# Transposing attention probabilities by DVE blocks and transfers through DRAM instead of on TensorE

## The chip, the cores and the metric

The kernel runs on one core of a Trainium2 chip. Its time is the device time of one execution in microseconds (us). Engines are called as the profile calls them: PE is TensorE (matmuls), PEld its weight loads, DVE VectorE, ACT ScalarE, POOL GpSimd, and SP the engine that issues the DMAs.

## The reference

One transformer block on x of 8 batches x 512 tokens x 256, float32. Only the attention part is touched by the change:

```python
h = _layernorm(x) * (1 + ca) + sa
q = einsum('bsd,hed->bhse', h, W_Q); k = ...W_K; v = ...W_V      # 16 heads of 128
scores = einsum('bhse,bhme->bhsm', q, k) / sqrt(128)
scores = where(causal, -1e9, scores)
pattern = softmax(scores, axis=-1)
z = einsum('bhsm,bhme->bhse', pattern, v)
x = x + ga * einsum('bhse,hde->bsd', z, W_O)
```

Behind it stands a second layer (gating over experts, gated feed-forward, a shared expert), which stays as it is.

## The kernel before

**Products in two parts.** Every float32 operand of a product is held as a rounded part (`_hi`) and the rest (`_lo`). `split_product` makes each product of three matmuls (hi by hi, and the two mixed ones). The rounded part is made by ACT, the rest by a subtraction on DVE or POOL.

**A step is a head.** There are 8 x 16 = 128 steps, each a head of a batch. `walk` runs the same `step` function on each engine's own instruction stream, and only semaphores hold the streams together. Since the causal mask leaves only the blocks on and under the diagonal, the 512 x 512 scores of a head are four row tiles of 128 rows with 128, 256, 384 and 512 columns: 1280 columns in all, ten blocks of 128 x 128.

On PE a step i does, in this order: the scores of head i, the weighted values of head i-1 (probabilities times v), queries and keys of head i+1, the projection of head i-1 by W_O, every second step the values of the next two heads, and at its end `transposes(i)`: ten 128 x 128 transposes (L707) of the probabilities of head i by matmuls with the identity, into PSUM. They are needed since the weighted values want keys on the partitions.

The others work beside it. DVE masks each row tile and takes its minimum (L531, scores are negated), ACT takes the exponential with its row sum (L384), DVE the reciprocal (L538, L542), and POOL scales three row tiles (L305), DVE the fourth (L545). After the transposes ACT rounds the transposed probabilities out of PSUM (L400) and DVE takes the rests (L561). In between ACT and DVE do the same rounding and rest for q and k (L354, L470), z (L426, L512) and v (L393, L557). POOL also splits the weights of the head after the next (`stage_weights`, L288 and L290).

**What sets the order.** Each engine runs its stream in the order written. `walk` keeps most steps in hardware loops of two heads. Once a batch DVE measures and centers the next batch's input (L451 to L462), splits it (L196), and multiplies the attention output by its gate (L519). SP moves the 512 KB of a batch's input and output once a batch.

Of the kernel before, what the change touches and what calls it, by code (L numbers as in the profile page):

```python
# [34 lines left out]
S_BANK = ({1: 0, 0: 2, 2: 2, 3: 1}, {1: 4, 0: 5, 2: 5, 3: 3})  # L35
S_COL = {1: 0, 0: 0, 2: P, 3: 0}
S_ORDER = (1, 0, 2, 3)
Z_BANK = (3, 1)
QK_BANK = ((4, 5), (0, 2))
V_BANK = (0, 3)  # L40
T_BANK = ((1, 2, 0), (3, 4, 5))
ACC_BANK = 6

T_HOLDS = (((0, 0),), ((1, 0), (3, 3 * P)), ((2, 0),))
T_WIDTH = (4 * P, 4 * P, 2 * P)

J_ORDER = (0, 1, 3, 2)
PT_AT = {0: 0, 1: 4 * P, 3: 7 * P, 2: 8 * P}


def tile_at(i):

    return P * (i * (i + 1) // 2)

# [12 lines left out]
def attention_layer(nc, shared, x, wqk_d, wv_d, wo_d, c_d, wmod_d, up_d, small, x1):  # L67


    psum, stage, mod_t, gates, ident, xin, ht32, ht, xres, y, up_loaded, small_loaded, y_free = shared  # L70
# [5 lines left out]
    SW = tile_at(NT)  # L76
    HEADS = B * H
# [3 lines left out]
    CHUNK = H * D // CHUNKS  # L81

    with ExitStack() as ctx:
# [24 lines left out]
        probs = sb("probs", [P, 2, SW])  # L108
        pt = pair_of("pt", [P, SW])
        z = pair_of("z", [P, SEQ])  # L110
        neg_max = sb("neg_max", [P, 2, NT])
        row_sum = sb("row_sum", [P, 2, NT])
        inv_sum = sb("inv_sum", [P, 2, NT])

        act_c = sb("act_c", [P, DC, B])
        gates8 = sb("gates8", [B, 2 * D])
# [5 lines left out]

        gates8_parts = [part[0:B, :] for part in z]
# [20 lines left out]
        wv_hi = sem("wv_hi")  # L144
        wv_split = [sem(f"wv_split{k}") for k in range(CHUNKS)]
        wo_hi = sem("wo_hi")
# [22 lines left out]
        p_norm_last = sem("p_norm_last")  # L169
        t_psum = sem("t_psum")  # L170
        t_hi = sem("t_hi")
        t_split = sem("t_split")
# [4 lines left out]
        acc_zero = sem("acc_zero")  # L177
# [6 lines left out]
        pick = wo_flat[0][0:B, (CHUNKS - 1) * CHUNK:(CHUNKS - 1) * CHUNK + B * P].rearrange("b (n p) -> b n p", n=B)  # L184
        acc = psum[:, ACC_BANK:ACC_BANK + 2, :].rearrange("p k (t n) -> p (k t) n", t=2)

        def weights_lo(eng, k, hi, parts, split):

            eng.wait_ge(hi, k + 1)
# [3 lines left out]
        def ht_split_lo(eng, b, c):  # L193

            alone(eng, ht_hi, b + 1)
            eng.tensor_tensor(ht[1][:, c, :], ht32[:, c, :], ht[0][:, c, :], ALU.subtract).then_inc(ht_split, 1)  # L196


        def walk(eng, step, batch_begin, last_begin, tail):

            step(0, 0, 0, 0, first=True)
            with eng.Fori(0, B - 1) as b:
                batch_begin(b)
                with eng.Fori(0, PAIRS - 2) as p:
                    step(b * H + p * 2 + 1, p * 2 + 1, 1, b)
                    step(b * H + p * 2 + 2, p * 2 + 2, 0, b, pair=p + 1)
                step(b * H + H - 3, H - 3, 1, b, measure=True)
                step(b * H + H - 2, H - 2, 0, b, pair=PAIRS - 1, center=True)  # L210
                step(b * H + H - 1, H - 1, 1, b, turn=True)
                step(b * H + H, 0, 0, b + 1, new=True)
            last_begin()
            with eng.Fori(0, PAIRS - 1) as p:
                step(p * 2 + (B - 1) * H + 1, p * 2 + 1, 1, B - 1)
                step(p * 2 + (B - 1) * H + 2, p * 2 + 2, 0, B - 1, pair=p + 1)
            step(HEADS - 1, H - 1, 1, B - 1, last=True)
            tail()
# [4 lines left out]
        def _(sp):  # L223
# [6 lines left out]
            sp.dma_start(stage[:, 0:CHUNK], wv_d[:, 0:CHUNK]).then_inc(wv_loaded[0], DMA_INC)  # L230
            for k in range(1, CHUNKS):
# [4 lines left out]
            sp.wait_ge(ln_psum, DC)  # L236
            sp.dma_start(xin[:], rows(x, 1)).then_inc(x_loaded, DMA_INC)

            sp.dma_start(xres[:], rows(x, 0)).then_inc(xres_loaded, DMA_INC)
            for k in range(CHUNKS):  # L240
                sp.wait_ge(wv_split[k], 1)
                sp.dma_start(stage[:, k * CHUNK:(k + 1) * CHUNK], wo_d[:, k * CHUNK:(k + 1) * CHUNK])\
                  .then_inc(wo_loaded[k], DMA_INC)
            for k in range(CHUNKS):
                sp.wait_ge(wo_split[k], 1)
            sp.dma_start(stage[:, 0:up_d.shape[1]], up_d).then_inc(up_loaded, DMA_INC)
            with sp.Fori(0, B - 2) as b:
                sp.wait_ge(ln_psum, b * DC + 2 * DC)
                sp.dma_start(xin[:], rows(x, b + 2)).then_inc(x_loaded, DMA_INC)
                sp.wait_ge(x1_ready, b + 1)  # L250
                sp.dma_start(rows(x1, b), y[:]).then_inc(y_free, DMA_INC)
                sp.dma_start(xres[:], rows(x, b + 1)).then_inc(xres_loaded, DMA_INC)

            sp.wait_ge(ln_psum, B * DC)
            sp.wait_ge(y_free, 2 * DMA_INC)
            sp.dma_start(xin[:], rows(x1, 0)).then_inc(x_loaded, DMA_INC)
            sp.wait_ge(x1_ready, B - 1)
            sp.dma_start(rows(x1, B - 2), y[:]).then_inc(y_free, DMA_INC)
            sp.dma_start(xres[:], rows(x, B - 1)).then_inc(xres_loaded, DMA_INC)
            for dst, src in small:  # L260
                sp.dma_start(dst, src).then_inc(small_loaded, DMA_INC)

            sp.wait_ge(x1_ready, B)
            sp.dma_start(rows(x1, B - 1), y[:]).then_inc(y_free, DMA_INC)

        @block.gpsimd
        def _(pool):
# [27 lines left out]
            ht_split_lo(pool, 0, 1)  # L295
            stage_weights(1, 1)

            def step(i, h, odd, b, pair=0, first=False, measure=False, center=False, turn=False,
                     new=False, last=False):
                if turn:  # L300
                    ht_split_lo(pool, b + 1, 1)
                alone(pool, sum_inv, i * 2 + 1)
                for t in S_ORDER[:-1]:
                    row = probs[:, odd, tile_at(t):tile_at(t + 1)]
                    pool.tensor_scalar(row, row, inv_sum[:, odd, t:t + 1], 1.0, ALU.mult, ALU.mult).then_inc(p_norm, 1)  # L305
                if new:

                    add_residual(b - 1)
                if first:
                    weights_lo(pool, 2, wv_hi, wv_flat, wv_split)  # L310
                    pool.wait_ge(wqk_rest_loaded, 2 * DMA_INC)
                if not last:
                    stage_weights(i + 2, 1 if turn else h + 2)
                if last:
                    ht_split_lo(pool, B, 1)
# [1005 lines left out]
```

## Time and profile before

| | |
|---|---|
| time, median of 3 runs (lowest, highest) | 1759.63 us (1759.57, 1761.87) |
| the profiled execution: its time, its span | 1760.62 us, 1758.1 us |
| PE busy, share of the span | 1694.1 us, 96% |
| DVE, ACT, POOL busy | 68%, 54%, 32% |
| DMA | 38.54 MB, 22 GB/s on average |
| mean granted PE clock | 0.988 |

The attention layer takes the first 1420 us or so, the second layer the rest. The page's busy shares are means over both. A duration of one instruction in the trace is longer than the distance from its start to the next start, since instructions of one engine overlap; where one engine's work is summed up, the starts count.

### The profile page before, as it was taken

What the parts mean: (1) busy time and instruction counts of PE and PEld (TensorE: products, weight loads), DVE (VectorE), ACT (ScalarE), POOL (GpSimd) and SP (SyncE); (2) the same over time, 40 slices, a digit from 0 to 9 for tenths busy, and PEclk for the clock granted to TensorE, in tenths of its full rate; (3) what the DMA queues carried; (4) which work ended last, traced back from release to release, by engine and by line L of the source; (5) the groups of instructions that cost most, each with busy time, mean ns of one, the idle gap of its engine ahead of it and who ended that gap; (6) DMA issues with size and microseconds to landing.
All of it is one profiled execution on the core that took longest, in us unless ns stands there. A gap on an engine that the chain in (4) does not pass through costs nothing. (4 is left out here: it accounts for less than half of the span.)

```text
span 1758.1 us, 34255 instructions
## 1 busy us (share of the span) xinstructions
PE 1694.1 (96%) x10744; PEld 1514.0 (86%) x10744; DVE 1196.6 (68%) x2992; ACT 947.4 (54%) x2177; POOL 557.2 (32%) x729
## 2 busy tenths in 40 slices
PE   7899999999999999999999999999999979999997
PEld 5899899989998999899989988999899957777776
DVE  5666766676667666766676667666766677776776
ACT  5555555556555555555565556555555554443333
POOL 3333333233234333332242333333322322222221
PEclk9899999999999999999999999999999999999999
DMA  7100010001000000100010001000000011111101
GB/s 263 61 0 0 1 36 0 0 0 36 0 0 18 18 0 0 36 0 0 0 36 0 0 0 36 0 0 0 25 0 0 0 60 36 45 38 36 36 24 37
DMA packets 28688, 38.54 MB, mean 22 GB/s; under 512 B 1783, under 2 KB 26366, under 8 KB 28414
## 3 DMA queue, kind: packets, MB, share of 16 engines
q1 hardware_dynamic: 28670, 38.31, 6.6%
q8 instruction: 10, 0.16, 0.0%
q14 instruction: 8, 0.07, 0.0%
HBM read 29.92 MB, written 8.39 MB: 22 GB/s over the span
## 5 line engine op out<-in xcount | busy, mean ns | idle before, releaser
L305 POOL TENSOR_SCALAR probs<-probs,inv_sum 128x256 f32<-128x256 f32 (+2 forms) x384 | 177.7, 480 | 683.0 <-DVE inv_sum L538 683.0
L384 ACT ACTIVATE probs<-probs,neg_max 128x256 f32<-128x256 f32 (+3 forms) x512 | 282.7, 554 | 180.1 <-DVE neg_max L531 180.1
L561 DVE TENSOR_TENSOR pt_lo<-psum,pt_hi 128x512 fp32r<-128x512 f32 (+1 forms) x384 | 207.3, 595 | 98.2 <-ACT pt_hi L400 93.6
L400 ACT ACTIVATE pt_hi<-psum 128x512 fp32r<-128x512 f32 (+1 forms) x384 | 174.4, 527 | 110.9 <-PE psum L707 110.9
L531 DVE CUSTOM_DVE_ANT_0 probs<-psum,mask 128x256 f32<-128x256 f32 (+3 forms) x512 | 219.8, 484 | 2.8 <-PE psum L590 2.2
L590 PE MATMUL psum<-ht_hi,ws_hi 128*128 128x512 f32 x512 | 202.5, 395 | 8.1 <-DVE ht_lo L196 8.1
L557 DVE TENSOR_TENSOR v_lo<-psum,v_hi 128x512 fp32r<-128x512 f32 x128 | 88.4, 691 | 167.5 <-ACT v_hi L393 167.5
L590 PE MATMUL psum<-ht_lo,ws_hi 128*128 128x512 f32 x512 | 201.6, 394 | 0.0
L590 PE MATMUL psum<-ht_hi,ws_lo 128*128 128x512 f32 x512 | 200.8, 392 | 0.0
L393 ACT ACTIVATE v_hi<-psum 128x512 fp32r<-128x512 f32 x128 | 76.6, 598 | 192.5 <-PE psum L590 192.5
L590 PE MATMUL psum<-kt_hi,qt_hi 128*128 128x256 f32 (+3 forms) x512 | 175.4, 342 | 1.4 <-DVE kt_lo L470 1.4
L290 POOL TENSOR_TENSOR ws_lo<-wqk,ws_hi 128x512 fp32r<-128x512 f32 x129 | 166.9, 1294 | 19.5 <-POOL ws_hi L288 17.3
L590 PE MATMUL psum<-kt_lo,qt_hi 128*128 128x256 f32 (+3 forms) x512 | 166.0, 324 | 0.0
L590 PE MATMUL psum<-kt_hi,qt_lo 128*128 128x256 f32 (+3 forms) x512 | 165.6, 323 | 0.0
L590 PE MATMUL psum<-pt_lo,v_hi 128*128 128x512 f32 (+3 forms) x512 | 165.0, 322 | 0.0
L590 PE MATMUL psum<-pt_hi,v_hi 128*128 128x512 f32 (+3 forms) x512 | 163.6, 319 | 1.1 <-DVE pt_lo L561 1.1
L590 PE MATMUL psum<-pt_hi,v_lo 128*128 128x512 f32 (+3 forms) x512 | 164.5, 321 | 0.0
L707 PE MATMUL psum<-ident,probs 128*128 128x128 f32 x1280 | 160.4, 272 | 0.0
L590 PE MATMUL psum<-wo_hi,z_hi 128*128 (+1 forms) x512 | 144.5, 282 | 9.0 <-DVE z_lo L512 9.0
L590 PE MATMUL psum<-wv_hi,ht_lo 128*128 (+1 forms) x512 | 143.6, 281 | 0.0
L590 PE MATMUL psum<-wv_lo,ht_hi 128*128 (+1 forms) x512 | 143.4, 280 | 0.0
L590 PE MATMUL psum<-wv_hi,ht_hi 128*128 (+1 forms) x512 | 143.3, 280 | 0.0
(159 smaller groups left out, 4274.0 us busy)
## 6 DMA issues: line engine op xcount, KB each, us to landing
xin<-in_x SPq DMA_DIRECT2D x8, 512.0 KB, 5.1
xres<-in_x SPq DMA_DIRECT2D x8, 512.0 KB, 4.6
x_dram<-y SPq DMA_DIRECT2D x8, 512.0 KB, 3.3
xin<-x_dram SPq DMA_DIRECT2D x8, 512.0 KB, 3.9
xres<-x_dram SPq DMA_DIRECT2D x8, 512.0 KB, 4.1
wqk<-in_wqk SPq DMA_DIRECT2D x1, 3584.0 KB, 18.3
block_out<-y SPq DMA_DIRECT2D x7, 512.0 KB, 3.2
stage<-in_wv SPq DMA_DIRECT2D x4, 512.0 KB, 10.6
```

Source lines behind the costliest of these rows:

```text
L290: pool.tensor_tensor(ws[1][:], src, ws[0][:], ALU.subtract).then_inc(w_staged, 1)
L305: pool.tensor_scalar(row, row, inv_sum[:, odd, t:t + 1], 1.0, ALU.mult, ALU.mult).then_inc(p_norm, 1)
L384: act.activation(row, row, ACT.Exp, bias=neg_max[:, odd, t:t + 1], scale=-1.0, accum_out=row_sum[:, odd, t:t + 1]).then_inc(p_exp, 1)
L393: act.activation(v[0][:, 2 * half:2 * half + 2, :].rearrange("p t n -> p (t n)"), psum[:, V_BANK[half], :], ACT.Copy).then_inc(v_hi, 1)
L400: act.activation(pt[0][:, n * 4 * P:n * 4 * P + T_WIDTH[n]], psum[:, T_BANK[odd][n], 0:T_WIDTH[n]], ACT.Copy).then_inc(t_hi, 1)
L531: dve.tensor_tensor_reduce(out=probs[:, odd, tile_at(t):tile_at(t + 1)], in0=psum[:, S_BANK[odd][t], S_COL[t]:S_COL[t] + width], in1=mask[ ...
L557: dve.tensor_tensor(out, psum[:, V_BANK[half], :], hi, ALU.subtract).then_inc(v_split, 1)
L561: dve.tensor_tensor(pt[1][:, at], psum[:, T_BANK[odd][n], 0:T_WIDTH[n]], pt[0][:, at], ALU.subtract).then_inc(t_split, 1)
L590: last = pe.matmul(out, stationary(s), moving(m), start=start and n == 0, stop=stop and n == len(PASSES) - 1, skip_group_check=skip)
L707: last = pe.transpose(psum[:, T_BANK[odd][n], col + (t - j) * P:col + (t - j + 1) * P], probs[:, odd, tile_at(t) + j * P:tile_at(t) + (j + ...
```

## The change

PE no longer transposes. A step now does this with a head's probabilities. DVE transposes them inside its partitions in 32 x 32 blocks (`turn_blocks`, five instructions over the ten 128 x 128 blocks), into `blocks`. SP stores `blocks` (640 KB) to a DRAM tensor `p_dram`, waits for it, and loads it back in four DMAs with the 32-row groups exchanged, straight into `pt_lo`. ACT rounds `pt_lo` into `pt_hi` (1280 columns in one instruction), and DVE subtracts that in place (`split_turned`, both inputs in SBUF). Since that takes time, the weighted values of head i-2 and the projection of head i-3 now stand in PE's step i, where it was i-1 for both.

Around it: the scores' row tiles go largest first (`S_ORDER`), one reciprocal serves all four, POOL scales all four row tiles, the values of a pair stand in the odd step, the loop body is two whole batches written out, the split of W_V and W_O and the spreading of the gates are dealt out over the first steps, and the work of once a batch stands in named steps (`MEASURE_AT` and so on). The core of the diff:

```diff
-            def transposes(i, odd):
-                pe.wait_ge(p_norm, i * (NT - 1) + NT - 1)
...
-                                    last = pe.transpose(
-                                        psum[:, T_BANK[odd][n], col + (t - j) * P:col + (t - j + 1) * P],
-                                        probs[:, odd, tile_at(t) + j * P:tile_at(t) + (j + 1) * P], ident[:])
...
+T_PIECES = ((3, 0, 3), (3, 3, 1), (2, 0, 3), (0, 0, 1), (1, 0, 2))
+            def turn_blocks(i, t, j, count):
+                dve.wait_ge(p_norm, i * NT + S_ORDER.index(t) + 1)
...
+                dve.transpose(blocks[:, :, first:first + 3 * (count - 1) + 1:3, :].rearrange("p c j q -> p j c q"),
+                              probs[:, at:at + count * P].rearrange("p (j c q) -> p j c q", c=QUADS, q=Q))\
+                   .then_inc(blocks_turned, 1)
+            def split_turned(i, two):
+                dve.wait_ge(pt_rounded, i + 1)
+                flat = [part[:].rearrange("p r s q -> p (r s q)") for part in (pt_hi[two], pt_lo[two])]
+                dve.tensor_tensor(flat[1], flat[1].bitcast(F32), flat[0], ALU.subtract).then_inc(pt_split, 1)
...
+            def step(i, h, b, n, before, first=False, last=False):          # SP
+                sp.wait_ge(blocks_turned, i * len(T_PIECES) + len(T_PIECES))
...
+                sp.dma_start(p_dram[two].rearrange("c p n -> p c n"),
+                             blocks[:].rearrange("p c s q -> p c (s q)")).then_inc(blocks_stored, DMA_INC)
+                sp.wait_ge(blocks_stored, i * DMA_INC + DMA_INC)
+                    sp.wait_ge(z_psum, before)
+                for c in range(QUADS):
+                    sp.dma_start(pt_lo[two][c * Q:(c + 1) * Q].bitcast(F32).rearrange("p r s q -> p r (s q)"),
+                                 p_dram[two, c].rearrange("(r i) n -> i r n", i=Q)).then_inc(pt_loaded[two], DMA_INC)
...
+            def step(i, h, b, n, before, first=False, last=False):          # ACT, behind the four exponentials
+                    qk_evacuate(i + 1)
+                    round_turned(i - 1, b, h - 1)
...
+                    z_evacuate(i - 2)
+                if h % 2:
+                    for half in range(2):
+                        act.wait_ge(v_psum, i + half)
...
```

On DVE, a step of the loop before, from the last mask to the scaling of the largest row tile (`neg_max` rows read out a minimum, ISA and REGISTER_ALU rows are bookkeeping):

```order
L531 ISA probs,neg_max<-psum,mask 128x512 [waits s_psum]
L531 ISA neg_max 128x1
L537 ISA
L538 RECIPROCAL inv_sum<-row_sum 128x3 [waits p_exp]
L512 TENSOR_TENSOR z_lo<-psum,z_hi 128x512 [waits z_hi]
L541 REGISTER_ALU
L542 RECIPROCAL inv_sum<-row_sum 128x1 [waits p_exp]
L543 ISA
L545 TENSOR_SCALAR probs<-probs,inv_sum 128x512 [waits sum_inv]
```

Behind these rows follow the q and k rests and three `pt_lo` rests, which wait for ACT's rounding out of PSUM (`t_hi`). The same engine in a step now, from behind the rest of q to the step's end:

```order
L512 REGISTER_ALU [waits blocks_stored]
L515 STREAM_TRANSPOSE blocks<-probs 128x3x4x32 [waits p_norm]
L515 STREAM_TRANSPOSE blocks<-probs 128x4x32 [waits p_norm]
L469 REGISTER_ALU
L470 SCALAR_TENSOR_TENSOR kt_lo<-psum,kt_hi 128x512 [waits qk_hi]
L512 REGISTER_ALU
L515 STREAM_TRANSPOSE blocks<-probs 128x3x4x32 [waits p_norm]
L512 REGISTER_ALU
L515 STREAM_TRANSPOSE blocks<-probs 128x4x32 [waits p_norm]
L515 STREAM_TRANSPOSE blocks<-probs 128x2x4x32 [waits p_norm]
L527 TENSOR_TENSOR z_lo<-psum,z_hi 128x512 [waits z_hi]
L523 TENSOR_TENSOR pt_lo<-pt_lo,pt_hi 128x1280 [waits pt_rounded]
```

The five block transposes came in and wait for POOL's scaling, the scaling of the largest tile left, the rest of z moved from between the reciprocals to behind the transposes, and the rest of the probabilities is one instruction at the step's end.

On POOL, a step of the loop before, its scaling and the weights of the head after the next:

```order
L305 TENSOR_SCALAR probs<-probs,inv_sum 128x256 [waits sum_inv]
L305 TENSOR_SCALAR probs<-probs,inv_sum 128x128
L305 TENSOR_SCALAR probs<-probs,inv_sum 128x384
L58 ISA
L288 CAST ws_hi<-wqk 128x512 [waits qk_psum]
L58 REGISTER_ALU
L290 TENSOR_TENSOR ws_lo<-wqk,ws_hi 128x512 [waits w_hi]
```

The three tiles were scaled in the order 256, 128, 384 columns. POOL in a step now:

```order
L320 TENSOR_SCALAR probs<-probs,inv_sum 128x512 [waits sum_inv]
L320 TENSOR_SCALAR probs<-probs,inv_sum 128x384
L320 TENSOR_SCALAR probs<-probs,inv_sum 128x128
L320 TENSOR_SCALAR probs<-probs,inv_sum 128x256
L64 REGISTER_ALU
L305 CAST ws_hi<-wqk 128x512 [waits qk_psum]
L64 REGISTER_ALU
L307 TENSOR_TENSOR ws_lo<-wqk,ws_hi 128x512 [waits w_hi]
```

POOL has the largest row tile in addition, and takes it first.

## Rows read from the trace of the kernel before

**Rows 1.** Windows, steady attention; columns: window, busy us (instructions) by engine, clock, DMA.
```profile
600.00:1200.00 600.00, 593.52 (x3948) 547.43 (x3947) 402.87 (x1059) 342.60 (x855) 198.68 (x289) 1.00 0.03 8
```

**Rows 2.** Timeline of PE over two steps; columns: start us, us, instruction, xcount.
```profile
609.13 1.25 PE L707 MATMUL psum<-ident,probs 128*128 128x128 f32 x10
610.13 0.36 PE L590 MATMUL psum<-kt_hi,qt_hi 128*128 128x256 f32 x1
...
612.13 0.39 PE L590 MATMUL psum<-pt_hi,v_hi 128*128 128x512 f32 x1
...
614.04 0.40 PE L590 MATMUL psum<-ht_hi,ws_hi 128*128 128x512 f32 x1
...
619.24 0.36 PE L590 MATMUL psum<-kt_hi,qt_hi 128*128 128x256 f32 x1
...
631.17 0.36 PE L590 MATMUL psum<-kt_hi,qt_hi 128*128 128x256 f32 x1
```

**Rows 3.** Timeline of SP: the stores of x1, one a batch.
```profile
224.18 0.43 SPq L251 DMA_DIRECT2D x_dram<-y  x1
...
395.94 0.40 SPq L251 DMA_DIRECT2D x_dram<-y  x1
```

**Rows 4.** Timeline of DVE within one step; idle time before it and releaser in brackets.
```profile
609.96 0.69 DVE L557 TENSOR_TENSOR v_lo<-psum,v_hi 128x512 fp32r<-128x512 f32 x1 [0.73 <-ACT v_hi L393]
...
612.26 0.41 DVE L531 CUSTOM_DVE_ANT_0 probs<-psum,mask 128x256 f32<-128x256 f32 x1
...
613.28 0.69 DVE L531 CUSTOM_DVE_ANT_0 probs<-psum,mask 128x512 f32<-128x512 f32 x1
```

**Rows 5.** Timeline of ACT: exponentials of that step, with z between them.
```profile
612.71 0.51 ACT L384 ACTIVATE probs<-probs,neg_max 128x256 f32<-128x256 f32 x1 [1.26 <-DVE neg_max L531]
...
614.24 0.60 ACT L426 ACTIVATE z_hi<-psum 128x512 fp32r<-128x512 f32 x1
614.73 0.71 ACT L384 ACTIVATE probs<-probs,neg_max 128x512 f32<-128x512 f32 x1
615.35 0.19 ACT L384 ACTIVATION_READ_ACCUMULATOR probs<-probs,neg_max 128x1 f32 x1
```

**Rows 6.** Groups by line and shape, 600 to 1200 us; busy us, mean ns | idle before.
```profile
L305 POOL TENSOR_SCALAR probs<-probs,inv_sum 128x384 f32<-128x384 f32 x56 | 32.8, 586 | 0.0
L348 ACT ACTIVATE ht_hi<-ht 128x1024 fp32r<-128x1024 f32 x3 | 3.2, 1077 | 0.0
L462 DVE TENSOR_SCALAR xin<-xin,mv,rstd 128x256 f32<-128x256 f32 x12 | 7.1, 654 | 0.0
L451 DVE BATCH_NORM_STATS2 stats<-xin 128x6 f32<-128x256 f32 x12 | 4.2, 410 | 0.0
```

**Rows 7.** DMA issues; KB each, median us from issue to landing.
```profile
xin<-x_dram SPq DMA_DIRECT2D x8, 512.0 KB, 3.9
xin<-in_x SPq DMA_DIRECT2D x8, 512.0 KB, 5.1
x_dram<-y SPq DMA_DIRECT2D x8, 512.0 KB, 3.3
block_out<-y SPq DMA_DIRECT2D x2, 256.0 KB, 2.1
```

**Rows 8.** Timeline of the first steps, and of the last (DVE, POOL, PE).
```profile
24.44 1.28 POOL L290 TENSOR_TENSOR ws_lo<-wqk,ws_hi 128x512 fp32r<-128x512 f32 x1
24.82 1.45 DVE L506 TENSOR_TENSOR z_lo<-gates,z_hi 8x512 fp32r<-8x512 f32 x1
24.95 0.38 PE L590 MATMUL psum<-kt_hi,qt_hi 128*128 128x256 f32 x1 [1.41 <-DVE kt_lo L470]
26.19 1.21 DVE L191 TENSOR_TENSOR wv_lo<-stage,wv_hi 128x1024 fp32r<-128x1024 f32 x1
...
1401.49 0.36 PE L590 MATMUL psum<-kt_hi,qt_hi 128*128 128x256 f32 x1
...
1415.90 0.28 PE L590 MATMUL psum<-wo_hi,z_lo 128*128 128x256 f32 x1
```

More of the change, by code:

```diff
@@ L184, in attention_layer, with walk, batch @@
         pick = wo_flat[0][0:B, (CHUNKS - 1) * CHUNK:(CHUNKS - 1) * CHUNK + B * P].rearrange("b (n p) -> b n p", n=B)
+        gates8_parts = [wo_flat[1][0:B, (CHUNKS - 1) * CHUNK + n * 2 * D:(CHUNKS - 1) * CHUNK + (n + 1) * 2 * D]
+                        for n in range(2)]
         acc = psum[:, ACC_BANK:ACC_BANK + 2, :].rearrange("p k (t n) -> p (k t) n", t=2)
         def weights_lo(eng, k, hi, parts, split):
-            eng.wait_ge(hi, k + 1)
+            eng.wait_ge(hi[k], 1)
             at = slice(k * CHUNK, (k + 1) * CHUNK)
             eng.tensor_tensor(parts[1][:, at], stage[:, at], parts[0][:, at], ALU.subtract).then_inc(split[k], 1)
[L193 to L217, printed above, removed]
+        def walk(eng, step, tail):
+            def batch(k, b, n, at, **ends):
+                for h in range(H):
+                    step(k * (2 * H) + (at + h), h, b, n, before=k * (2 * H) + (at + h - 1) if h else b * H - 1, **ends)
+            batch(0, 0, 0, 0, first=True)
+            with eng.Fori(0, (B - 2) // 2) as k:
+                for n in (1, 0):
+                    batch(k, k * 2 + (2 - n), n, (2 - n) * H)
+            batch(0, B - 1, 1, HEADS - H, last=True)
             tail()
@@ L244, in _ @@
[L244 to L252, printed above, removed]
@@ L266, in _, with tail @@
+            def tail():
+                sp.wait_ge(x1_ready, B)
+                sp.dma_start(rows(x1, B - 1), y[:]).then_inc(y_free, DMA_INC)
+            walk(sp, step, tail)
         @block.gpsimd
@@ L294, in _ @@
             stage_weights(0, 0)
-            ht_split_lo(pool, 0, 1)
+            pool.wait_ge(ht_hi, 1)
+            pool.tensor_tensor(hts[0][1][:, 1, :], ht32[:, 1, :], hts[0][0][:, 1, :], ALU.subtract).then_inc(ht_split, 1)
             stage_weights(1, 1)
[L298 to L308, printed above, removed]
-                if first:
[L310 to L315, printed above, removed]
-                if measure:
-                    layer_norm_rstd(b + 2)
-                if first:
-                    layer_norm_rstd(1)
-                    for k in (0, 1):
-                        weights_lo(pool, k, wo_hi, wo_flat, wo_split)
@@ L330, in _ @@
+            walk(pool, step, lambda: None)
         @block.scalar
@@ L522, in gate_output, with step @@
                 last.then_inc(acc_gated, 1)
-            def step(i, h, odd, b, pair=0, first=False, measure=False, center=False, turn=False,
-                     new=False, last=False):
-                if turn:
-                    ht_split_lo(dve, b + 1, 0)
-                for n, t in enumerate(S_ORDER):
-                    alone(dve, s_psum, i * 3 + (1, 2, 2, 3)[n])
+            def step(i, h, b, n, before, first=False, last=False):
+                if not first or h >= 1:
+                    alone(dve, blocks_turned, i * len(T_PIECES))
+                for k, t in enumerate(S_ORDER):
+                    alone(dve, s_psum, i * 3 + S_DONE[k])
```

531 lines of the change are left out of this document (277 added, 254 removed).

## The prediction, made before the changed kernel ran

> **What bounds the kernel now.** The change lies in the attention layer, so I read that stage before anything that is a mean over the span. First the windows: PE is busy 593.5 of 600 us at full clock, DVE 403, ACT 343, POOL 199 [rows 1]. Then the timeline of PE: two steps run from 610.13 to 631.17 us, 21.04 us, with no wait named in them [rows 2]. From batch to batch the stores of x1 stand 171.76 us apart [rows 3], 21.47 us for two steps or 10.735 a step, so the turn of a batch costs 0.43 us per pair beside the pure 21.04. PE is the bound, and work taken off it shortens the layer until another loop is longer than what PE has left. That loop is what has to be found, hence the timelines of DVE and ACT and the DMA issues.
>
> **What leaves PE.** The ten transposes of a step take from 609.13 to 610.13 [rows 2], 1.00 us. Without them PE needs 19.04 us for two steps and 19.47 with the turn of the batch. Were PE still the bound, 127 steps would give back 127 us.
>
> **What DVE's own loop then is.** DVE runs its stream in order, and now has a gap in it that nothing fills: between the masks of a head and its block transposes stand the exponentials on ACT and the scaling on POOL. I lay out one step from the start of its first mask.
> - Masks: from 612.26 to 613.28 + 0.69 [rows 4], 1.71 us. Three of them (768 columns) take 1.02 from start to start, 1.33 ns a column with all overhead. I use that for instructions up to 512 columns.
> - The exponentials run from 612.71 to 615.35 + 0.19, less the 0.49 that z sits between them [rows 5]: 2.34 us. With the largest tile first they begin 0.73 after the first mask begins (0.69 and the read-out), so the reciprocal comes at 3.1.
> - ACT rounds q next (0.6, as z in [rows 5]): 3.7. DVE's rest of q, 512 columns, 0.68: 4.4. POOL's scaling of the largest tile hides here: 0.59 us for 384 columns [rows 6], by columns 0.78 for 512, from 3.4 on.
> - Five block transposes, 1280 columns. The trace has none. At the masks' rate 1.70 us; below, half of that if the engine moves two columns at a time, above, double if four-byte elements go at half rate. I take 1.70, the rate of the nearest rows. With the rest of k (0.68): 6.8.
> - Rest of z 0.68: 7.5. The new rest of the probabilities, 1280 columns at the rate of the 1024-column rest in SBUF, 1.21 [rows 8]: 1.51, so 9.0. The three PSUM rests that it replaces, and the scaling of the largest tile, go.
>
> The Trainium skill (VectorE: DVE Perf Modes, section The three transpose paths) gives 311 ns for a 128 x 128 block in two-byte elements; ten would be an estimated 3.1 us instead of 1.7, the pair of steps 2.8 us longer, and the kernel about 1890 us. No row here shows it, and five instructions have less overhead than ten.
>
> Two such steps are 18.0 us, and the odd one adds two rests of v, 1.36: 19.3. Once a batch come the measuring (4.2 us in three batches), the centering (7.1) [rows 6], two gate products and two input rests of 512 columns (2.7 together): 6.5 us a batch, 0.8 a pair. PE hid these; a DVE that is the bound pays them: 20.1. The second rest of v waits for PE and ACT, as now for 0.73 us [rows 4]; most of that falls away since DVE is late there, and I keep 0.3. DVE's loop: 20.4 us a pair.
>
> **What the DRAM loop is.** The round trip hangs between the transposes of head i and ACT's rounding in step i+1. ACT does nothing behind that wait: z, v and the next exponentials queue behind it, and DVE for them. On SP the loads, then x's own transfers, queue behind the store. Counted again from the first mask of head i: transposes done 6.8; round trip R; rounding of 1280 columns, by the 1024 at 1.08 [rows 6], 1.35; z's rounding 0.6, z's rest 0.7, two rests of v 1.36, the rest of the probabilities 1.51; then the masks of head i+2 start. That is 12.3 + R for two steps. R: a store of 512 KB lands after 3.3 us and one of 256 KB after 2.1 [rows 7], so 640 KB at 3.9; loads of 512 KB from DRAM scratch 3.9, so 640 KB at about 4.8, less something since four DMAs of 160 KB share the engines from the first issue on: 4.2. With an estimated 0.1 for each of the two wake-ups R is 8.3, and this loop 20.6 us. Bounds: with 2.1 for the store and 3.9 for the loads R is 6.2; with the input's 5.1 per 512 KB [rows 7] for the loads, 6.4, R is 10.5.
>
> **Sum.** The longest of the three loops is 20.6, nearly level with DVE's 20.4. A step is 10.3 instead of 10.735; 127 steps give 55 us. At the ends: the layer ran from 24.95 to the last step's 1401.49 [rows 8], 1376.5, which is 13 more than 127 steps of 10.735, spent on spreading the gates and splitting weights in the first step. That work is dealt out now; I count 5 us back (0 to 13). The last head pays its latency in full: transposes done some 9.2 after its step begins (DVE some 2.5 behind PE, an estimate), R 8.3, rounding and rest 2.9, weighted values 1.9 (612.13 to 614.04 [rows 2]), z 1.3, projection 1.4: 25, where it was 1415.90 - 1401.49 = 14.4. That costs 11. So the span goes from 1758.1 by -55 -5 +11 to 1709, the execution (2.5 outside its span) to 1711.5, and as the profiled one was 1.0 above the median, 1710.
>
> At nothing I cost three things. Two whole batches written out as one loop body need more instruction code: covered if it arrives ahead, at most the 3.4 us a batch (8 x 0.43) that the turn costs today. The weighted values read their moving operand in runs of 32 columns: nothing if runs don't matter; if a 512-column matmul cost as much as four of 128, 3 x 10 x 0.10 instead of 1.91, PE would need 2.2 us more a pair. POOL was busy 3.5 us a step (199 us by 57 steps of 10.5 [rows 1]) and gets 0.78 more, which leaves it off the path; SP's three transfers of x a batch fall into steps of their own.
>
> **The rivals.**
> *PE stays the bound.* The transposes go faster than the masks, or R is short, and neither loop reaches PE. Then a pair is 19.47 and an estimated 0.5 for the scores that wait for the rest of v (they share PSUM banks with v): 127 x (10.735 - 9.985) = 95 us, with the ends' +6 about 1670. For it: my durations are sums with overhead, and R's lower bound is 6.2. Against: DVE's loop has no slack by any row.
>
> *The DRAM round trip decides, slower than before.* From 12.3 + R = 21.47 on, so R above 9.2 (9.1 with the ends), every microsecond costs 63.5. At R = 10.5 a pair is 22.8: 127 x 0.665 = 84 us and the ends' 6: about 1850. For it: four loads queue behind each other and share the engines, the medians in [rows 7] come from a nearly idle DMA system (the table's 22 GB/s on average), whereas 640 KB twice in 10.3 us are 127 GB/s all the time. Against: with the median landings of scratch transfers R stays under 9, and only the loads from the input reach beyond.
>
> *DVE and POOL get in each other's way.* The new rest has both inputs in SBUF. Where such an instruction ran beside POOL's rest of the weights, it took 1.45 us for 512 columns [rows 8], where PSUM rests take 0.69 [rows 4]: 0.76 more. If each step's rest meets POOL so, DVE's loop is 20.4 + 1.5 = 21.9: 127 x 0.215 = 27 and 6, about 1793. Against: the rest stands at DVE's step end, when POOL has mostly finished its 4.3 us. The Trainium skill (SBUF — State Buffer, section Who interferes with whom) says that a DVE instruction with two SBUF inputs contends with a GpSimd instruction that reads SBUF, and that the later one waits for the whole of the other; the 1.45 agrees.
>
> **How the numbers follow.** The forecast, two loops of 20.4 to 20.6: 0.48, itself 1685 to 1745. PE the bound: 0.20. The round trip above 9.1: 0.20. Contention, or the short-run matmuls, or transposes at half rate: 0.08. Between these, within 0.2% (3.5 us, about what a measurement of this kernel can tell from no change): 0.04. Faster 0.68, same 0.04, slower 0.28. The range goes down past PE's floor to 1655 and up to 1800, which leaves out the round trip above some 10 us, and dear transposes.
>
> **What would show it.** PE without L707 rows, with short waits for v's rest, and busy about 92% in steady attention. DVE over 90% busy there, or the sum of its busy time and its waits for the last exponential; ACT waiting in front of the 1280-column rounding for a landing (the DRAM loop) or hardly (DVE's). Batches 164 to 165 us apart. The store's landing 3.9 and the loads' 4.2 in the DMA table; the transposes 1.7 a head from start to start. I am wrong if ACT waits for landings by more than a microsecond a step, if the transposes take over 2.5 us a head, or if the rest of the probabilities takes over 1.6.

## The result and the profile after

The changed kernel takes 1697.55 us (median, 1695.79 to 1699.35) where the kernel before takes 1759.6: a ratio of 0.9647, 95% interval 0.963 to 0.9665. It is 62 us faster; 50 were forecast.

First the windows of the changed kernel over the stretch of [rows 1], and the stores of x1 on SP as in [rows 3].

```profile
600.00:1200.00 600.00, 568.93 (x3560) 509.48 (x3560) 464.72 (x1174) 338.07 (x774) 240.17 (x360) 0.99 0.44 138
```

```profile
258.73 0.42 SPq L261 DMA_DIRECT2D x_dram<-y  x1
423.00 0.40 SPq L261 DMA_DIRECT2D x_dram<-y  x1
...
1242.09 0.44 SPq L261 DMA_DIRECT2D x_dram<-y  x1
```

PE went from 593.5 busy us of 600 to 568.9, DVE from 403 to 465, and the DMA engines, idle before at a share of 0.03, are at 0.44 and move 138 GB/s. From 258.73 to 1242.09 lie six batches, 163.9 us each where it was 171.76: 10.24 us a step, or 20.49 for two. (The body of the loop is two batches long and batches differ by up to 3 us, so they are compared below over the same five, from the second store on: 163.8 here, 20.48 a pair.)

The ends of the layer, on PE: the first scores, the scores of the last step, and the last projection.

```profile
25.24 0.47 PE L601 MATMUL psum<-kt_hi,qt_hi 128*128 128x512 f32 x1 [1.50 <-DVE kt_lo L470]
...
1328.98 0.40 PE L601 MATMUL psum<-kt_hi,qt_hi 128*128 128x512 f32 x1
...
1353.44 0.28 PE L601 MATMUL psum<-wo_hi,z_lo 128*128 128x256 f32 x1
```

From first to last scores 1303.7 us pass (1376.5 before, [rows 8]), 72.8 less; behind them 24.5 (14.4 before), 10.1 more; with 0.3 at the start and 1.6 less behind the layer that makes the 64 by which the span fell, from 1758.1 to 1694.0.

Two steps on DVE (timeline; in brackets the idle time before an instruction and its releaser):

```profile
641.96 0.76 DVE L515 STREAM_TRANSPOSE blocks<-probs 128x384 f32<-128x384 f32 x2
642.64 0.65 DVE L470 SCALAR_TENSOR_TENSOR kt_lo<-psum,kt_hi 128x512 fp32r<-128x512 f32 x1
643.22 1.07 DVE L515 STREAM_TRANSPOSE blocks<-probs 128x384 f32<-128x384 f32 x3
644.22 0.65 DVE L527 TENSOR_TENSOR z_lo<-psum,z_hi 128x512 fp32r<-128x512 f32 x1
644.79 1.27 DVE L571 TENSOR_TENSOR v_lo<-psum,v_hi 128x512 fp32r<-128x512 f32 x2
645.99 1.47 DVE L523 TENSOR_TENSOR pt_lo<-pt_lo,pt_hi 128x1280 fp32r<-128x1280 f32 x1
647.38 0.68 DVE L545 CUSTOM_DVE_ANT_0 probs<-psum,mask 128x512 f32<-128x512 f32 x1
...
650.43 0.18 DVE L552 RECIPROCAL inv_sum<-row_sum 128x4 f32<-128x4 f32 x1 [1.33 <-ACT probs L395]
...
652.78 1.08 DVE L515 STREAM_TRANSPOSE blocks<-probs 128x384 f32<-128x384 f32 x3
654.96 0.69 DVE L527 TENSOR_TENSOR z_lo<-psum,z_hi 128x512 fp32r<-128x512 f32 x1 [1.11 <-ACT z_hi L376]
```

The five transposes (lines L515) take 0.68 and 1.00 from start to start, 1.68 a head. In every step DVE stands 1.3 us for the last exponential. In the second of the two steps it also waits 1.11 for z, and that comes through ACT from DRAM, as the next two timelines show: SP's store and loads of the head transposed until 644.29, and ACT's rounding of it.

```profile
644.32 0.38 SPq L243 DMA_DIRECT2D p_dram<-blocks  x1
648.49 1.73 SPq L249 DMA_DIRECT2D pt_lo<-p_dram  x4
```

```profile
653.17 1.28 ACT L370 ACTIVATE pt_hi<-pt_lo 128x1280 fp32r<-128x1280 f32 x1 [1.81 <-DMA pt_lo<-p_dram]
654.35 0.58 ACT L376 ACTIVATE z_hi<-psum 128x512 fp32r<-128x512 f32 x1
```

From the store's issue at 644.32 to the rounding at 653.17 pass 8.85 us, of which 4.17 belong to the store. Of 58 heads in the window ACT waited for the landing in 35, and there the way from store to rounding took 8.15 us in the mean (7.59 to 10.14).

The waits of DVE, PE and ACT from 600 to 1200 us (in total, times, longest):

```profile
DVE inv_sum L552 <- ACT probs L395: 76.7, 58, 1.3
DVE z_lo L527 <- ACT z_hi L376: 28.8, 40, 1.6
DVE qt_lo L470 <- ACT qt_hi L365: 18.3, 59, 0.6
DVE v_lo L571 <- ACT v_hi L410: 9.3, 19, 0.7
...
PE psum L601 <- DVE v_lo L571: 24.5, 29, 1.7
...
ACT pt_hi L370 <- DMA pt_lo<-p_dram: 35.2, 35, 1.8
```

Here is the question that the trace alone can't answer. DVE's busy time and its waits fill the window (464.7 + 76.7 + 28.8 + 18.3 + 9.3 and 2.1 of smaller ones), and so do PE's (568.9 + 24.5 and 6.6): both look like the bound, and ACT waits for landings besides. A wait that fills an engine's window can be the cause of the pace or its consequence.

### The profile page after: what moved, and what is told of

Read it like the earlier page. It is cut to its first block and busy times, and to the rows that moved or that the text cites. A ratio compares the mean times of both kernels' runs of the same rounds, so it can differ in the third digit from the quotient of the medians.

```text
span 1694.0 us, 30449 instructions
## 1 busy us (share of the span) xinstructions
PE 1577.4 (93%) x9464; PEld 1372.1 (81%) x9464; DVE 1282.5 (76%) x3124; ACT 894.4 (53%) x1905; POOL 635.0 (37%) x851
## 5 line engine op out<-in xcount | busy, mean ns | idle before, releaser
L320 POOL TENSOR_SCALAR probs<-probs,inv_sum 128x512 f32<-128x512 f32 (+3 forms) x512 | 263.0, 533 | 712.0 <-DVE inv_sum L552 712.0
L395 ACT ACTIVATE probs<-probs,neg_max 128x512 f32<-128x512 f32 (+3 forms) x512 | 281.8, 552 | 410.7 <-DVE neg_max L545 410.7
L601 PE MATMUL psum<-kt_hi,qt_hi 128*128 128x512 f32 (+3 forms) x512 | 176.8, 345 | 74.5 <-DVE v_lo L571 56.3
L515 DVE STREAM_TRANSPOSE blocks<-probs 128x384 f32<-128x384 f32 (+2 forms) x640 | 235.8, 414 | 1.3 <-POOL probs L320 1.3
L545 DVE CUSTOM_DVE_ANT_0 probs<-psum,mask 128x512 f32<-128x512 f32 (+3 forms) x512 | 220.4, 485 | 5.2 <-PE psum L601 3.9
L370 ACT ACTIVATE pt_hi<-pt_lo 128x1280 fp32r<-128x1280 f32 x128 | 163.0, 1274 | 77.4 <-DMA pt_lo<-p_dram 76.8
L523 DVE TENSOR_TENSOR pt_lo<-pt_lo,pt_hi 128x1280 fp32r<-128x1280 f32 x128 | 203.0, 1586 | 0.5 <-ACT pt_hi L370 0.5
L601 PE MATMUL psum<-kt_hi,qt_lo 128*128 128x512 f32 (+3 forms) x512 | 166.0, 324 | 0.0
L601 PE MATMUL psum<-kt_lo,qt_hi 128*128 128x512 f32 (+3 forms) x512 | 165.9, 324 | 0.0
L601 PE MATMUL psum<-wo_hi,z_hi 128*128 128x256 f32 x512 | 143.5, 280 | 5.9 <-DVE z_lo L527 5.9
```

The costliest lines, as they stand in the source:

```text
L320: pool.tensor_scalar(row, row, inv_sum[:, t:t + 1], 1.0, ALU.mult, ALU.mult).then_inc(p_norm, 1)
L370: act.activation(pt_hi[h % 2][:].rearrange("p r s q -> p (r s q)"), pt_lo[h % 2][:].bitcast(F32).rearrange("p r s q -> p (r s q)"), ACT.Copy)\
L395: act.activation(row, row, ACT.Exp, bias=neg_max[:, t:t + 1], scale=-1.0, accum_out=row_sum[:, t:t + 1]).then_inc(p_exp, 1)
L515: dve.transpose(blocks[:, :, first:first + 3 * (count - 1) + 1:3, :].rearrange("p c j q -> p j c q"), probs[:, at:at + count * P].rearrang ...
L523: dve.tensor_tensor(flat[1], flat[1].bitcast(F32), flat[0], ALU.subtract).then_inc(pt_split, 1)
L545: dve.tensor_tensor_reduce(out=probs[:, tile_at(t):tile_at(t + 1)], in0=psum[:, S_BANK[t], S_COL[t]:S_COL[t] + width], in1=mask[:, SEQ - w ...
```

## The experiments

Three loops are to be told apart: DVE's own stream, the DRAM loop (transposes, store, loads, rounding, z, masks), and PE's stream with its wait for the rests of v. Of the first four runs, three lengthen or shorten one of them, and one asks where the late stores come from.

**Loads that don't wait.** A head's loads take what the head before has stored, so nothing waits for its own store.

```diff
-                sp.wait_ge(blocks_stored, i * DMA_INC + DMA_INC)
+                sp.wait_ge(blocks_stored, DMA_INC if first and h == 0 else i * DMA_INC)
...
-                                 p_dram[two, c].rearrange(
+                                 p_dram[0 if first and h == 0 else 1 - two, c].rearrange(
```

> The loads of head i take what was stored for head i-1 and so do not wait for head i's store (the probabilities that are used are another head's; every instruction is still there). The round trip falls from about 8.3 us (store 3.1 or 4.1, loads 4.7) to some 5 us. Theory A, the DRAM loop sets the pace: DVE's wait for the rounded z in the even step (1.1 us a pair of steps) goes, the pair falls from 20.5 us to PE's floor of about 20.0 or DVE's 19.4, and the time to 1655 to 1670 us. Theory B, DVE's own order of work sets it and the landing only fills time that DVE would wait anyway: 1690 to 1700 us.

Measured: 1688.25 us, ratio 0.9595 (0.9567 to 0.9623). ACT's wait for landings is gone (first row), and yet a batch takes what it took (second fence: 1234.68 - 415.76 over five is 163.8).

```profile
ACT pt_hi L370 <- DMA pt_lo<-p_dram: 1.7, 4, 0.9
```

```profile
415.76 0.40 SPq L261 DMA_DIRECT2D x_dram<-y  x1
...
1234.68 0.43 SPq L261 DMA_DIRECT2D x_dram<-y  x1
```

7 of the 9 us that were saved lie ahead of the second store (415.76 against 423.00), where the weights are still being loaded. In steady state another loop is at least as long as the DRAM loop.

**The store twice.** Each head's blocks are stored a second time, to a place that nobody reads, and the loads wait for that as well.

```diff
                 sp.wait_ge(blocks_stored, i * DMA_INC + DMA_INC)
+                sp.dma_start(p_dram[2 + two].rearrange("c p n -> p c n"),
+                             blocks[:].rearrange("p c s q -> p c (s q)")).then_inc(stored_again, DMA_INC)
+                sp.wait_ge(stored_again, i * DMA_INC + DMA_INC)
```

> The store is made a second time, to another part of the DRAM tensor, and waited for too, before the loads are issued: the round trip grows by 3 to 4 us. Theory A: every microsecond costs 63.5 us, so 1697 + 3.5 x 63.5, about 1890 to 1950 us, with ACT's wait for the landing grown by as much in each step. Theory B: the first 2 to 3 us of it disappear in ACT's idle time, 1700 to 1760 us.

Measured: 1911.3 us, ratio 1.0863 (1.0831 to 1.0894). A pair takes 23.86 us (the five batches from 486.50 to 1440.79), 3.38 more, for a round trip that is 3.57 longer (mean from the first store's issue to the second's, 50 heads). So the round trip has hardly any slack upwards, 0.2 us: by this run the DRAM loop alone is 23.86 - 3.57 = 20.29 us. The windows show a granted clock of 0.93 here, against 0.99 in the changed kernel, so the figure is an upper one; the run with half waits below puts it at 20.14 or less.

```profile
600.00:1200.00 600.00, 518.50 (x3031) 461.79 (x3031) 395.39 (x1003) 286.41 (x659) 206.01 (x306) 0.93 0.54 174
```

**The halves of the scratch swapped.** Heads of even and odd number exchange their places in DRAM.

```diff
-                sp.dma_start(p_dram[two].rearrange
+                sp.dma_start(p_dram[1 - two].rearrange
```

> In the changed kernel's trace the store of an even head lands after 3.1 us and that of an odd head after about 4.0. Each has its own half of the DRAM tensor; here the two halves are exchanged. If the half makes the difference, the even heads' stores now take 4.0 and the odd heads' 3.1, the 1.1 us wait of the even step goes and one appears in the odd step; time 1680 to 1710 us. If the step makes it (what else runs beside it), the landings stay as they were and the time within 3 us of 1697.6.

Measured: 1703.84 us, ratio 0.9684 (0.9614 to 0.9753), not to be told from the changed kernel. Late stores (3.9 to 4.8 us instead of 3.1) still fall on the same parity of steps, so the place in DRAM is not their cause. What they coincide with is in the last section.

**Ten idle transposes on PE.** They stand ahead of the weighted values and write where those begin.

```diff
                 pe.wait_ge(pt_split, i + 1)
+                for k in range(SLOTS):
+                    pe.transpose(psum[:, Z_BANK, (k % NT) * P:(k % NT + 1) * P], ident[:], ident[:])
```

> Ten transposes of the identity are put back on PE in each step, in front of the weighted values, into the bank that these overwrite: 1.0 us more PE work a step, no one waits for them. If PE was only just hidden under the two loops (19.5 to 20.0 of 20.5 us a pair), the pair becomes 19.5 + 2.0 + 0.5 = 22.0 us and the time about 1790 us. If PE has room for them, 1700 to 1720 us.

Measured: 1809.88 us, ratio 1.0286 (1.0256 to 1.0316). On PE's timeline the ten cost 1.01 us, 2.02 a pair:

```profile
667.29 1.25 PE L687 MATMUL psum<-ident 128*128 128x128 f32 x10
668.30 0.48 PE L601 MATMUL psum<-pt_hi,v_hi 128*128 128x512 f32 x1
```

A batch is 179.0 us (from 450.64 to 1345.69, five), a pair 22.38, more than the 22.0 expected. 2.02 us of work lengthen the pair by 1.90, so PE is the bound here. If its waits are what they would be without the ten, its loop is 22.38 - 2.02 = 20.36 us a pair: 0.12 less than the changed kernel takes. PE's busy time per pair is 576.00 / 600 x 22.38 - 2.02 = 19.46; the other 0.90 are waits, 0.70 of them for the rests of v (18.7 us in 600, the longest 0.75). The batches take 177.3 and 181.5 us in turn; the 20.15 that expectations below use is from the shorter ones.

From here the runs take work or waits off one loop of the changed kernel, then off two.

**The rest of the probabilities on GpSimd.** One instruction of each step moves.

```diff
-                dve.wait_ge(pt_rounded, i + 1)
-                dve.tensor_tensor(flat[1], flat[1].bitcast(F32), flat[0], ALU.subtract).then_inc(pt_split, 1)
...
                     stage_weights(i + 2, h + 2 if h < H - 1 else 1)
+                if not first or h >= 1:
+                    split_turned(i - 1, 1 - h % 2)
...
+                pool.wait_ge(pt_rounded, i + 1)
+                pool.tensor_tensor(flat[1], flat[1].bitcast(F32), flat[0], ALU.subtract).then_inc(pt_split, 1)
```

> The rest of the transposed probabilities goes from DVE to GpSimd, behind its rest of the weights; everything else is as in the changed kernel. Theory (three loops nearly level: PE 20.15 us a pair by the run with ten idle transposes, DVE 20.27 by the run with free loads, DRAM 20.51): DVE loses 1.48 us a step and the DRAM loop one rest, so PE alone is left and the pair falls to 20.15, 127 x 0.18 = 23 us less, about 1675; to 1650 if the scores then wait less for DVE's rest of v. GpSimd needs about 1.25 x 2.38 = 3.0 us for it, from its rest of the weights on, some 645 to 648 us where the weighted values start at 651.6, so it is in time. Rival 1 (contention: the rest on GpSimd reads SBUF while DVE does its rests and masks): DVE's instructions beside it grow by more than a microsecond a step and the time is 1700 to 1760. Rival 2 (the landing alone sets the pace, through the rounding and z): unchanged at 1697.

Measured: 1683.38 us, ratio 0.9568 (0.9546 to 0.9591). GpSimd's timeline shows the price, 2.97 us for what DVE does in 1.48, and room for it (it starts as soon as ACT has rounded):

```profile
648.96 2.97 POOL L313 TENSOR_TENSOR pt_lo<-pt_lo,pt_hi 128x1280 fp32r<-128x1280 f32 x1 [0.28 <-ACT pt_hi L378]
```

DVE lost some 3 us of work a pair, and the pair fell by 0.22, to 20.26 (from 417.83 to 1228.38, five batches). Neither rival came: DVE's instructions of every step kept their length (a rest of q 692 ns in both runs, a rest of v 687 where it was 682), and the pace did move. What did grow is work of once a batch that reads SBUF: a rest of the input from 0.68 to 1.64 us, a piece of the centering from 0.41 to 0.81.

**The rest of the probabilities in DVE's gap.** It stays on DVE and goes behind the next step's masks, where DVE waits for the last exponential.

```diff
+                if not first or h >= 2:
+                    split_turned(i - 2, h % 2)
                 dve.wait_ge(p_exp, i * NT + NT)
                 dve.reciprocal(inv_sum[:], row_sum[:]).then_inc(sum_inv, 1)
...
-                if not first or h >= 1:
-                    split_turned(i - 1, 1 - h % 2)
```

> The rest of the transposed probabilities stays on DVE but moves from the end of a step to behind the masks of the next one, where DVE waits 1.33 us for the last exponential. Theory (three level loops): the rest of 1.48 us fills the gap but for 0.15, so DVE's loop falls by 2.7 us a pair to 17.6, the DRAM loop by 1.3 to 19.2, and PE's 20.15 a pair is left: about 1675, to 1650 if the scores then wait less for the rest of v. The wait of the reciprocal for the last exponential (76.7 us in 600) nearly vanishes. Rival 1 (the landing alone sets the pace): 1690 to 1697. Rival 2 (the weighted values, which now get the rest up to 3 us later, make PE wait): PE's wait for the rest of the probabilities shows in its rows and the time is 1700 or more.

Measured: 1681.32 us, ratio 0.9554 (0.9538 to 0.957). DVE's timeline shows that the gap is filled: the reciprocal follows the rest without waiting.

```profile
649.62 1.49 DVE L523 TENSOR_TENSOR pt_lo<-pt_lo,pt_hi 128x1280 fp32r<-128x1280 f32 x1
651.04 0.18 DVE L554 RECIPROCAL inv_sum<-row_sum 128x4 f32<-128x4 f32 x1
```

The pair is 20.31 (from 414.79 to 1227.09), again just PE's loop. On PE's list of waits one is left of any size:

```profile
PE psum L602 <- DVE v_lo L573: 20.3, 28, 0.9
```

The scores' second tile is written to the PSUM bank that the first half of v has left, and PE waited for both halves before it.

**PE's wait by halves.** The second and third tiles wait for the first half of v, the fourth for the second.

```diff
-                    if t == 2:
-                        if h % 2 == 0 and not (first and h == 0):
-                            pe.wait_ge(v_split, i)
+                    if t in (2, 1) and h % 2 == 0 and not (first and h == 0):
+                        pe.wait_ge(v_split, i - t // 2)
+                    if t == 2:
```

> The changed kernel; alone PE's wait of the scores for both rests of v becomes two waits: the tile in the first of v's PSUM banks waits for the first rest, the tile in the second bank for the second. It takes up to 0.7 us a pair off PE's loop and leaves DVE's work and the DRAM round trip alone. Theory (the pace of the changed kernel is DVE's own loop, 20.48 us a pair, with the round trip level and PE's 20.3 beneath): not more than 0.1 us a pair, 1690 to 1697. Rival 1 (PE's loop is what decides, entangled with DVE's through v and z): 0.5 us a pair, 32 us less, about 1665.

Measured: 1684.66 us, ratio 0.9584 (0.956 to 0.9608). The pair falls by 0.34 to 20.14 (from 424.13 to 1229.63), more than the theory in the expectation allows and less than its rival. PE's wait for v goes from 24.5 us to 10.1, and ACT's for landings from 35.2 to 49.0:

```profile
PE psum L601 <- DVE v_lo L571: 10.1, 21, 1.1
...
ACT pt_hi L370 <- DMA pt_lo<-p_dram: 49.0, 44, 1.9
```

So it was PE's loop that held the changed kernel, and with 0.34 off the others are reached.

**PE's wait by halves and the loads that don't wait,** together, with DVE's stream as it is; this was to show how long that stream is by itself.

> The changed kernel with two loops relieved at once and DVE's work left as it is: the loads don't wait for the store of their own head (they take what the head before has stored, so the probabilities are those of another head), and PE waits for the two rests of v one by one. Alone the first left the steady batch at 163.8 us and the second took 2.7 us off it. Theory A (PE's loop of 20.36 us a pair and the DRAM loop of 20.1 to 20.4 are the two level ones, and DVE's own, the 20.48 less the 0.98 a pair that it waits for z, is 19.5): the pair falls to 19.5 to 19.7, a batch to 156 to 158, the time to about 1640. Theory B (DVE's own loop is 20.1 to 20.4, as predicted): the batch stays at 161 and the time at 1678 to 1685.

Measured: 1662.54 us, ratio 0.945 (0.9434 to 0.9466); a batch of 160.2 (from 411.18 to 1212.08), a pair of 20.02. Theory A falls: its batch of 156 to 158 isn't reached. B's 161 was nearly met; its time was missed by 15 us since free loads save 13 at the start once more (second store of x1 at 411.18, against 424.13 with the half waits alone). What DVE waits for shows that little but its own order of work holds it now: hardly z any more, only the exponentials, q and v. The wait for v comes from PE through ACT, 14.9 us in 600 or 0.5 a pair, so 20.0 is an upper figure for DVE's own loop.

```profile
DVE inv_sum L552 <- ACT probs L395: 79.6, 60, 1.3
DVE qt_lo L470 <- ACT qt_hi L365: 18.1, 60, 0.3
DVE v_lo L571 <- ACT v_hi L410: 14.9, 29, 0.7
DVE z_lo L527 <- ACT z_hi L376: 3.7, 4, 0.9
```

Theory A failed in part since it took the rest of the probabilities at its price of then. Its group of this run (mean ns) against that of the changed kernel and of the run with the rest in the gap, in this order:

```profile
L523 DVE TENSOR_TENSOR pt_lo<-pt_lo,pt_hi 128x1280 fp32r<-128x1280 f32 x61 | 103.7, 1700 | 0.0
```

```profile
L523 DVE TENSOR_TENSOR pt_lo<-pt_lo,pt_hi 128x1280 fp32r<-128x1280 f32 x59 | 93.0, 1577 | 0.0
```

```profile
L523 DVE TENSOR_TENSOR pt_lo<-pt_lo,pt_hi 128x1280 fp32r<-128x1280 f32 x60 | 89.2, 1487 | 0.0
```

The less DVE waits for z, the more often its rest falls beside GpSimd's work: 30 of 60 rests took over 1.55 us here, 7 of 59 in the changed kernel, none in the gap. Against the changed kernel that is 0.12 us a rest, 0.25 a pair; the wait for v grew by 0.2 a pair besides.

**The gap and the halves together:** both edits above.

> The same edit of PE's wait on top of the rest of the probabilities moved into DVE's gap. Theory (there PE is the only bound, 20.3 us a pair, of which 0.69 is the wait for the rests of v): the pair falls by 0.55 to 0.69, 35 to 44 us, about 1640. Rival 1 (PE's loop no bound there either; the landing of the round trip is): 1670 to 1681. Rival 2 (DVE's masks just start earlier and wait elsewhere, for z): about half, 1660.

Measured: **1637.89 us** (1634.93 to 1642.85), ratio 0.9314 (0.9292 to 0.9336), the fastest version with the reference's computation. The pair is 19.55 (from 407.57 to 1189.46), 0.76 less than with the gap alone where 0.55 to 0.69 was expected, and the windows show PE where it was in the kernel before, at its bound, with next to no wait for v:

```profile
600.00:1200.00 600.00, 591.67 (x3731) 537.46 (x3731) 483.43 (x1239) 361.16 (x814) 253.05 (x375) 1.00 0.48 147
```

```profile
PE psum L602 <- DVE v_lo L573: 0.5, 2, 0.3
```

Alone the gap gave 16 us and the halves 13; together they give 60. That is what loops of nearly one length look like: shorten one and the next holds.

**The halves with the rest on GpSimd,** for comparison:

> The same edit of PE's wait on top of the rest of the probabilities given to GpSimd. Theory: as with the rest in DVE's gap, about 1640, a few us less than that if the 2.95 us on GpSimd disturb nothing, since DVE then has 1.5 us a step more to spare. Rival (GpSimd becomes late: it was busy 414 of 600 us, its rest ends just ahead of the weighted values): 1660 or more, with PE waiting for the rest of the probabilities.

Measured: 1648.83 us, ratio 0.9375 (0.9359 to 0.939); the pair is 19.66 in the profiled execution, which with 1641.75 was the shortest of four. By the medians it is 11 us slower than with the rest in the gap, and not for a late rest on GpSimd: in steady state PE has no wait for it. DVE's gap for the exponentials is back (78.1 us of 600), which the other version fills with work, and PE waits 6.8 us for v; that these are the whole of the 11 us is not shown.

**The gap, the halves, and the loads that don't wait:**

> The rest in DVE's gap and the half waits, and the loads no longer wait for the store of their own head (they take what the head before has stored, so the probabilities are those of another head). It shows what the round trip still costs once DVE and PE are relieved. Theory (PE the only bound): the same as with the round trip, 1640, less some 5 at the ends. Rival (the round trip is next, 19.2 us a pair and more where a store lands late): 1620 to 1630.

Measured: 1627.65 us, ratio 0.9252 (0.9234 to 0.9271), 10 us less. Nearly all of it lies at the start again: the second store of x1 is issued at 397.70 us instead of 407.57. A pair is 19.49 (five batches from there to 1177.29), 0.06 less, with PE busy 592.59 of 600: in steady state the round trip is hidden, and PE alone is the bound, as the theory had it. The time itself lies in the rival's range, 1620 to 1630, since the start gave 10 us where the theory counted 5 at the ends.

## Why the prediction was right, and where it was not

The forecast, 1710 in a range of 1655 to 1800, was 12 us too long. By its steps:

- *What leaves PE.* Right. PE's busy time per pair, 568.93 / 600 x 20.48 = 19.42, is the forecast floor of 19.47. The step behind it was mis-sized: 0.5 us a pair for scores that wait for the rests of v, where the run with idle transposes shows 0.70 and 0.20 of other waits. PE's loop is 20.36, not 19.97. That the weighted values read runs of 32 columns cost nothing, as counted: they take 1.93 us (median) where they took 1.91.
- *DVE's own loop.* 20.4 forecast, at most 20.0 in the run with two loops relieved. The transposes, taken at the masks' rate, are right (1.68 measured, 1.70 forecast; the bounds were half and double), and so is the wait for the exponentials: from the masks' start at 647.38 to the reciprocal 3.05, forecast 3.1. The rest of the step was taken too long, all of it durations with their overhead where the timeline above goes from start to start: transposes done after 6.5 us, not 6.8, z's rest 0.57, not 0.68, the two of v 1.20, not 1.36, the rest of the probabilities 1.39, not 1.51. That is 1.2 a pair; GpSimd's contention and a longer wait for v gave some of it back. Here a 128 x 128 instruction took 270 ns, one over three blocks 564, and the ten blocks in five instructions 1.68 us from start to start. The Trainium skill's 311 ns for a block of two-byte elements (VectorE: DVE Perf Modes, section The three transpose paths) would make ten an estimated 3.1 us; the measurement decides.

```profile
L515 DVE STREAM_TRANSPOSE blocks<-probs 128x384 f32<-128x384 f32 x118 | 66.6, 564 | 0.0
L515 DVE STREAM_TRANSPOSE blocks<-probs 128x128 f32<-128x128 f32 x118 | 31.8, 270 | 0.0
```

- *The DRAM loop.* 12.3 + 8.3 = 20.6. The round trip was 8.15 in the mean where ACT waited for it, but its parts were off against each other: the store 3.1 (median; mean 3.28) where 3.9 was taken from smaller transfers, the loads with the wake-ups 4.9 where 4.2 + 0.2 was. With the half waits a pair takes 20.14, so the loop is at most that; with the round trip at its 8.15, what stands beside it is at most 12.0, not 12.3.
- *The longest of the three decides.* The rule held but for 0.12, and the order of the three was wrong. Forecast: DRAM 20.6, DVE 20.4, PE 19.97. Measured: PE 20.36, DRAM at most 20.14, DVE at most 20.0; together 20.48, 0.12 over the longest. The trace shows where that much is lost: once a batch PE waits 1.74 us for the rests of v, where no wait for v is longer than 0.75 with the idle transposes, and 1 us a batch is 0.12 a pair. DVE is late there: two of its rests have run beside GpSimd (the first of them below, behind GpSimd's addition of the residual), and it has measured the next batch's input.

```profile
724.33 2.36 POOL L328 TENSOR_TENSOR y<-y,xres 128x1024 f32<-128x1024 f32 x1
725.08 2.96 DVE L523 TENSOR_TENSOR pt_lo<-pt_lo,pt_hi 128x1280 fp32r<-128x1280 f32 x1
...
747.27 0.44 PE L601 MATMUL psum<-kt_hi,qt_hi 128*128 128x384 f32 x1 [1.74 <-DVE v_lo L571]
```

That the sum came out, 10.3 us a step forecast and 10.24 measured, was luck: the DRAM and DVE loops were forecast at least 0.4 too long, and PE's, which decides, 0.4 too short. So the first rival, PE staying the bound, was what happened in steady state, at a floor that was 25 us higher than the one given for it (127 / 2 x 0.39): 1670 + 25 is 1695.

- *The ends.* The tail is 24.5 where 25 was forecast: right in its total, with the last head's round trip in the open. The start was mis-sized: of the 13 us beyond 127 full steps, 10 came back (1303.7 - 127 x 10.243 leaves 2.8), and 5 were counted.
- *Nothing for more instruction code.* It did cost something. Once in two batches, at the turn of the loop, PE stands with no releaser that the profile shows ("issue"), while packets of the instruction queues are moved: 1.55 us in the changed kernel, 3.06 with the idle transposes.

```profile
849.66 0.49 PE L601 MATMUL psum<-kt_hi,qt_hi 128*128 128x512 f32 x1 [1.55 <-issue]
```

Over five batches two such stops are 0.08 us a pair here; with the idle transposes the batches with a stop take some 4 us more than the others. That PE waits for code there is read from the coincidence. Instruction packets also coincide with late stores (last section). Since the DRAM loop isn't the longest, that cost nothing in steady state, as the run with free loads shows.

- *GpSimd's contention.* Forecast as mostly absent; 1.58 us a rest instead of 1.49 in the changed kernel, so it is there, small in the mean: two or three rests a batch meet GpSimd's work. The one shown above ended 1.35 us after GpSimd's addition, and one of 1.82 us (at 734.94) as long after GpSimd's rest of the weights (734.12 + 1.29): each waited for it. The Trainium skill (SBUF — State Buffer, section Who interferes with whom) says that a DVE instruction with two SBUF inputs contends with a GpSimd instruction that reads SBUF. These rests agree, and so do the three means above; DVE's PSUM reads of every step kept their length beside the rest on GpSimd.
- *What was said to show it wrong.* ACT waits more than a microsecond for a landing in some steps, but 0.6 a step in the mean (35.2 us in 58 heads), and without these waits (free loads) the pace stays. The transposes stay under their 2.5 us. The rest of the probabilities is under its 1.6 in the mean (1.58), but over it in 7 of 59 steps.

## What to carry to other kernels

When work is taken off the engine that is the bound, lay out every loop that passes through the engines that take it over, and expect the new pace to be held by several of nearly one length: an edit that relieves one of them then shows two or three tenths of a microsecond, and only two edits together show what each was worth (here 16 and 13 us alone, 60 together). A wait that fills an engine's window doesn't make it the bound; lengthen a loop and shorten it, and see which of the two moves the time. And look at what a single wait on a counter guards: PE waited for two PSUM banks where the next matmul needed one.

## What the runs showed of the hardware

A store of 640 KB landed after 3.1 us in 47 of the 59 heads from 600 to 1200 us, and after 3.26 to 4.79 in 12. In 10 of these 12 a packet of queue q8, which carries instructions, was moved in the first 2 us behind the store's issue, and these are the ten that landed 0.8 to 1.7 us late; of the 47 none had one so early. The DMA views of two such stretches of 5 us, the late store of 644.32 and the punctual one of 653.97 (GB/s in 40 slices of 0.125 us, the instruction queue, the store):

```profile
GB/s 0 0 0 0 0 0 0 131 0 0 0 0 0 41 297 379 379 348 410 358 399 348 348 399 379 430 369 154 21 20 31 20 31 20 20 31 10 0 0 0
...
q8 instruction: 1, 0.02, 1.6%
...
p_dram<-blocks SPq DMA_DIRECT2D x1, 640.0 KB, 4.2
```

```profile
GB/s 0 0 0 0 0 0 0 0 0 0 0 0 0 0 0 246 410 369 430 369 420 389 389 410 369 430 379 379 246 10 0 0 0 0 0 0 0 0 0 10
...
p_dram<-blocks SPq DMA_DIRECT2D x1, 640.0 KB, 3.1
```

Both run at some 380 GB/s for 1.7 us, from 0.8 to 0.9 us after the issue on; the late one then trails for over a microsecond at 20 to 31 GB/s. The packet of instructions stands in the slice at 131 GB/s ahead of it. The trace holds sixteen completions for each store, as many as there are DMA engines: at the late store of 644.32 fifteen had come by 3.07 us and the last came at 4.15; so a single completion was late, here and in 11 of the 12. The changed kernel's loop body is twice as long, and its page counts these packets:

```profile
q8 instruction: 69, 1.13, 0.3%
```

where the kernel before had 10. That the packet holds up one engine's share of the store is read from the coincidence, the trailing rate and the completions; it wasn't tried. It is not the only cause of a late store: in the run with the gap and the halves, 7 of 11 had no such packet in their first 2 us.
